# Residual sum on TensorE, its copy on ScalarE, and a reordered head, in a fused attention and expert kernel

## What was changed

The residual sum moves into PSUM: a product of the identity and x opens the attention's bank, the attention's products add to it, and ScalarE, after the next chunk's squares, copies the sum out. The bias split for the key and value projections goes to GpSimd, with the bank's bias products behind all four context products for chunk 0; TensorE's idle products before the first work become 52 instead of 24. The sums of squares of chunks 2 and 3 are made on GpSimd. The copy of keys and values stands ahead of the roots on ScalarE. VectorE takes the statistics of the next input at the end of a step, not at the beginning of the following one.

```diff
+            def split_biases():          # in GpSimd's list; gone from VectorE's
+                pool.wait_ge(bias_loaded, 16)
+                left = bkv_sb[:, :]
+                for r in range(3):
+                    row = slice(32 * r, 32 * r + 1)
+                    order.add(pool.tensor_copy(bkv_rows[row, :], left[row, :]))
+                    order.wait()
+                    if r < 2:
+                        order.add(pool.tensor_copy(bkv_part[:, r, :], left))
+                        order.wait()
+                        order.add(pool.tensor_tensor(bkv_rest[:, r, :], left, bkv_part[:, r, :], ALU.subtract))
+                        order.wait()
+                        left = bkv_rest[:, r, :]
+                pool.sem_inc(bias_ready, 1)
+            def sum_squares(s):          # GpSimd, for s in (2, 3)
+                squares = sq[:, :, :, :].rearrange("p g a (h i) -> p (g a h) i", i=HD)
+                sums_of = ss[:, :, :, :].rearrange("p g a h -> p (g a h)")
+                after(pool, kv_squared, s)
+                order.add(pool.tensor_tensor(fours[:, :, :], squares[:, :, 0:4], squares[:, :, 4:8], ALU.add))
+                order.wait()
+                order.add(pool.tensor_tensor(twos[:, :, :], fours[:, :, 0:2], fours[:, :, 2:4], ALU.add))
+                order.wait()
+                after(pool, kv_rooted, s - 1)
+                order.add(pool.tensor_tensor(sums_of, twos[:, :, 0], twos[:, :, 1], ALU.add))
+                order.wait()
+                pool.tensor_scalar(sums_of, sums_of, L2_EPS * L2_EPS, None, ALU.max).then_inc(norms_ready, 1)
...
@@ ScalarE @@
+            def residual(a):
+                after(act, attended, a)
+                if a >= ROWS_RING:
+                    w = unit_of(a - ROWS_RING)
+                    act.wait_ge(x1_stored[w], 16)
+                    act.wait_ge(rows_sent[w], 16 * scatters(w))
+                act.copy(rows[:, a % ROWS_RING, :, 0:D], ps_o).then_inc(x1_made, 1)
...
                     act.activation(sq[:, :, :, :], ps_kv, ACT.Square).then_inc(kv_squared, 1)
+                if valid(s - 2):
+                    residual(s - 2)
+                if valid(s) and s > 0:
                     after(act, x_turned, s)
                     after(act, q_projected, s - 1)
                     act.copy(xnt[:, :], ps_t).then_inc(xnt_made, 1)
                 if valid(s):
+                    after(act, state_summed, s - 2)
+                    act.copy(kvb[:, s % 2], ps_kv).then_inc(kv_copied, 1)
                     if u is None:
                         roots(s)
-                    after(act, state_summed, s - 2)
-                    act.copy(kvb[:, s % 2], ps_kv).then_inc(kv_copied, 1)
...
@@ VectorE @@
-                dve.tensor_tensor(rows[:, a % ROWS_RING, :, 0:D], x_sb[:, a % RING], ps_o, ALU.add).then_inc(x1_made, 1)
...
-                if valid(n):
-                    stats(n)
...
-                if valid(a):
-                    residual(a)
                 if p1 is not None:
                     experts_of(late, shift_ready)
+                if valid(n + 1):
+                    stats(n + 1)
                 if valid(a):
                     stats2(a)
...
@@ TensorE @@
-            idle_products(24)
+            idle_products(52)
...
+                    pe.wait_ge(x_loaded[unit_of(a)], 16)
+                    after(pe, x1_made, a - 1)
+                    pe.matmul(ps_o[:, :, :], ident[:, :], x_sb[:, a % RING], start=True, stop=False)
                     after(pe, qt_made, a)
                     after(pe, state_made, a)
-                    after(pe, x1_made, a - 1)
...
-                                            start=True, stop=True)
+                                            start=False, stop=g == G - 1)
```

More of the change, by code:

```diff
@@ L42 @@
 UNASKED = SLOT_TILES * EXPERTS // TOP_K * 9 // 8
+POOL_SUMS = (2, 3)
 PAIR = 2
@@ L122, in build @@
         bkv_sb = sb("bkv_sb", [P, 2 * D])
-        bkv_rest = sb("bkv_rest", [P, 2 * D])
-        bkv_part = sb("bkv_part", [P, 3, 2 * D], BF16)
+        bkv_rest = sb("bkv_rest", [P, 2, 2 * D])
+        bkv_part = sb("bkv_part", [P, 2, 2 * D], BF16)
         bkv_rows = sb("bkv_rows", [P, 2 * D], BF16)
@@ L147, in build @@
         sq = sb("sq", [P, G, 2, D])
+        fours = sb("fours", [P, G * 2 * HEADS, 4])
+        twos = sb("twos", [P, G * 2 * HEADS, 2])
         ss = sb("ss", [P, G, 2, HEADS])
@@ L349, in _ @@
             order = Local(pool, pool_order)
+            def split_biases():
[24 more added lines that the diff above has]
+                pool.tensor_scalar(sums_of, sums_of, L2_EPS * L2_EPS, None, ALU.max).then_inc(norms_ready, 1)
             pool.memset(ones[:, :], 1.0).then_inc(ones_made, 1)
+            order.add(pool.memset(bkv_rows[:, :], 0.0))
             order.add(pool.memset(ident[:, :], 0.0))
@@ L380, in _ @@
             pool.drain().then_inc(pads_cleared, 1)
+            split_biases()
+            for s in POOL_SUMS:
+                sum_squares(s)
             def keep_pace(u, pair):
@@ L497, in _ @@
                     act.wait_ge(small_loaded, 16 * 4)
+                if s == 0:
+                    after(act, x_turned, s)
+                    act.copy(xnt[:, :], ps_t).then_inc(xnt_made, 1)
                 if valid(s):
@@ L525, in _ @@
                     act.activation(kv_norm[:, :, :, :], ss[:, :, :, :], ACT.Sqrt).then_inc(kv_rooted, 1)
+                    if s == 0:
+                        norm1(n)
                     after(act, q_projected, s)
@@ L528, in _ @@
                     act.activation(qt[:, s % 2, :], ps_q, ACT.Identity, bias=bq_sb[:, :]).then_inc(qt_made, 1)
-                if valid(n):
+                if valid(n) and s != 0:
                     norm1(n)
@@ L589, in means @@
             def means(s):
-                order.wait("sums 1" if valid(s + 1) else "sums 2")
+                order.wait("sums 2" if valid(s - 2) else "sums 1")
                 for ln in range(2)[norms_of(s)]:
@@ L729, in step @@
                                                 AX.X, ALU.add), "in chunk")
-                if valid(s):
+                if valid(s) and s not in POOL_SUMS:
                     sum_squares(s)
@@ L807, in step @@
                     choices_of(late)
[L809 to L826, removed]
             def low_part(e, which):
@@ L836, in low_part @@
                                       ALU.subtract).then_inc(weights_low, 1)
-            split_biases()
+            stats(0)
             for s in STEPS:
@@ L909, in centre_wi, with turn_input @@
                 pe.matmul(centred(e), centre[:, :], wi_sb[:, e % 2, :], start=True, stop=True).then_inc(wi_centred, 1)
+            def turn_input(n):
+                after(pe, x_normed, n)
+                for g in range(G):
+                    ins = pe.transpose(ps_t[:, P * g:P * (g + 1)], xn[:, n % 2, g, :], ident[:, :])
+                ins.then_inc(x_turned, 1)
             for s in STEPS:
@@ L946, in _ @@
                     after(pe, kv_copied, s)
[L947 to L952, removed]
+                    if n == 0:
+                        for g in range(G):
+                            pe.matmul(ps0[:, 256 * g:256 * (g + 1)], ct_sb[:, 0, P * g:P * (g + 1)], wkv_sb[:, :],
+                                      start=g % 2 == 0, stop=False)
+                        turn_input(0)
+                        pe.wait_ge(bias_ready, 1)
+                        for g in range(G):
+                            ins = pe.matmul(ps0[:, 256 * g:256 * (g + 1)], ones[:, :], bkv_rows[:, :],
+                                            start=False, stop=g % 2 == 1)
+                    else:
+                        for g in range(G):
+                            bank = ps0[:, 256 * g:256 * (g + 1)]
+                            pe.matmul(bank, ct_sb[:, n % RING, P * g:P * (g + 1)], wkv_sb[:, :], start=True, stop=False)
+                            ins = pe.matmul(bank, ones[:, :], bkv_rows[:, :], start=False, stop=True)
                     ins.then_inc(kv_projected, 1)
@@ L1000, in _ @@
                     idle_products(16)
-                if valid(n):
-                    after(pe, x_normed, n)
+                if valid(n) and n > 0:
                     if valid(l):
                         after(pe, x1t_made, l)
-                    elif valid(s):
+                    else:
                         after(pe, xnt_made, s)
-                    for g in range(G):
-                        ins = pe.transpose(ps_t[:, P * g:P * (g + 1)], xn[:, n % 2, g, :], ident[:, :])
-                    ins.then_inc(x_turned, 1)
+                    turn_input(n)
             idle_products(5)
```

## What the kernel has to compute

```python
# attention without softmax, 16 heads of 8, per sequence
qp = layernorm(x) @ Wq.T + bq
kp, vp = ctx @ Wk.T + bk, ctx @ Wv.T + bv
kh, vh = l2_normalize(split(kp)), l2_normalize(split(vp))
kv = einsum('bhsi,bhsj->bhij', kh, vh)
x = x + einsum('bhli,bhij->bhlj', split(qp), kv)
# experts: top 2 of 8, capacity 1280 tokens an expert, hidden width 512
weights = softmax(layernorm(x) @ W_router.T + b_router)
x = x + sum over chosen experts of weight * (relu(layernorm(x) @ W_in[e]) @ W_out[e])
```

## Baseline

| | us |
|---|---|
| median of 3 runs | 392.17 (390.69 to 395.66) |
| the profiled execution | 392.03, span 390.2, mean granted clock of TensorE 0.882 |
| busy: PE, DVE, ACT, POOL | 305.2, 227.4, 217.6, 215.1 |
| attention stage, by the timeline | about 0 to 210 of the span |
| residual on VectorE (L647), 16 times | 11.0, each 0.687 |

### Profiler output for the unedited kernel

The page is one execution under the profiler, slowest core; times in us unless marked ns, Lnnn a source line. Parts: engine busy times, 40 slices in busy tenths (PEclk is TensorE's granted clock), DMA queues, the critical chain, the costliest instruction groups (busy, mean ns, idle before and its releaser), DMA issues. The chain is left out here.

```text
span 390.2 us, 6948 instructions
## 1 busy us (share of the span) xinstructions
PE 305.2 (78%) x2323; PEld 259.3 (66%) x2323; DVE 227.4 (58%) x899; ACT 217.6 (56%) x432; POOL 215.1 (55%) x191
## 2 busy tenths in 40 slices
PE   5888778786696596777986999969898798969800
PEld 4556556664375366456675899969888797969700
DVE  4788877979476765784788555544545263524300
ACT  1978837657284454563443666745756476736500
POOL 3000564166557446365700486868686877858682
PEclk9999969799696696696599999998999899989965
DMA  5703233061341613012015445546474647454342
GB/s 193 278 3 108 68 88 137 9 215 53 95 167 55 197 40 123 30 35 87 16 70 165 110 35 109 83 68 127 47 149 35 157 41 159 35 104 34 29 34 20
DMA packets 23939, 35.21 MB, mean 90 GB/s; under 512 B 4173, under 2 KB 16074, under 8 KB 23904
## 3 DMA queue, kind: packets, MB, share of 16 engines
q0 software_dynamic: 14400, 11.16, 20.0%
q1 hardware_dynamic: 8928, 23.27, 17.8%
q10 hardware_dynamic: 576, 0.33, 0.3%
HBM read 18.82 MB, written 16.66 MB: 91 GB/s over the span
## 5 line engine op out<-in xcount | busy, mean ns | idle before, releaser
L452 POOL DMA_INDIRECT out_dram<-y_sb,token x80 | 123.7, 1547 | 64.3 <-issue 32.8
L413 POOL DMA_INDIRECT slots_dram<-rows,place_no x90 | 87.8, 976 | 103.0 <-DVE place_no L788 47.4
L889 DVE SCALAR_TENSOR_TENSOR hid_lo<-ps,hid_hi 128x1024 fp32r<-128x1024 f32 x39 | 47.8, 1225 | 65.6 <-ACT hid_hi L571 59.9
L1038 PE MATMUL ps<-xgt_hi,wi_hi 128*128 128x256 f32 x160 | 52.8, 330 | 0.8 <-DVE xgt_lo L850 0.8
L949 PE MATMUL ps<-wkv_sb,ct_sb 128*128 128x256 f32 x128 | 42.3, 432 | 9.9 <-ACT kvb L509 6.9
L1047 PE MATMUL ps<-hid_hi,wo_hi 128*128 128x256 f32 x160 | 48.4, 303 | 1.3 <-DVE hid_lo L889 0.7
L1039 PE MATMUL ps<-xgt_lo,wi_hi 128*128 128x256 f32 x160 | 46.3, 289 | 0.0
L1040 PE MATMUL ps<-xgt_hi,wi_lo 128*128 128x256 f32 x160 | 46.2, 289 | 0.0
L1049 PE MATMUL ps<-hid_hi,wo_lo 128*128 128x256 f32 x160 | 45.6, 285 | 0.0
L1048 PE MATMUL ps<-hid_lo,wo_hi 128*128 128x256 f32 x160 | 45.5, 285 | 0.0
L571 ACT ACTIVATE hid_hi<-ps 128x1024 fp32r<-128x1024 f32 x39 | 40.0, 1025 | 4.7 <-PE ps L1040 2.3
(11 more groups left out here) (126 smaller groups left out, 640.0 us busy)
## 6 DMA issues: line engine op xcount, KB each, us to landing
xg<-slots_dram SPq DMA_DIRECT2D x8, 576.0 KB, 4.0
out_dram<-rows SPq DMA_DIRECT2D x7, 576.0 KB, 3.2
x_sb<-x_dram SPq DMA_DIRECT2D x7, 512.0 KB, 5.8
ct_sb<-ctx_t_dram SPq DMA_DIRECT2D x7, 512.0 KB, 8.4
wi_sb<-w_in_dram SPq DMA_DIRECT2D x8, 256.0 KB
wo_sb<-w_out_dram SPq DMA_DIRECT2D x8, 256.0 KB
slots_dram<-rows,place_no POOLq DMA_INDIRECT x90
out_dram<-y_sb,token POOLq DMA_INDIRECT x80
```

Source lines behind the costliest of these rows:

```text
L413: pool.indirect_dma_start(slots[:, :], bass.IndirectOffsetOnAxis(ap=place_no[:, u % PLACES_RING, j:j + 1], axis=0), rows[:, c % ROWS_RING, ...
L452: pool.indirect_dma_start(out_parts, bass.IndirectOffsetOnAxis(ap=token[:, e, j:j + 1], axis=0), y_sb[:, e % 2, j, :], None, compute_op=AL ...
L889: dve.scalar_tensor_tensor(hid_lo[:, i % 2, :], [ps0, ps1][i % 2][:, :], 0.0, hid_hi[:, i % 2, :].bitcast(F32), ALU.max, ALU.subtract).the ...
L1038: pe.matmul(bank, w_hi, xgt_hi[:, i % 2, :], start=True, stop=False)
```

## Timing with the edit

Run time went down by 1.1%.

| | before | after |
|---|---|---|
| median of 20 runs, us | 392.95 | 389.42 (384.31 to 392.99) |
| ratio after to before, 95% interval | | 0.9886 (0.9854 to 0.9917) |
| the profiled execution, us | 392.03 | 390.19 (span 388.4) |
| mean granted clock of TensorE | 0.882 | 0.908 |
| busy PE, DVE, ACT, POOL, us | 305.2, 227.4, 217.6, 215.1 | 309.6, 213.6, 226.3, 225.3 |

The change takes 3.5 us off the median, where 10 us were forecast. The single runs scatter by about 2%, so only differences of several microseconds are read from one trace.

What follows compares the result with a forecast made beforehand. Attention stage, about 12 to 210 us: TensorE nearly full in the first steps, later idle waiting for others at a lower clock. 392 - 18 - 6 - 2 + 17 = 383, put at 382 us for more clock kept; range 369 to 396.

Steps and rivals of the forecast that it cites:

- keys before roots: Attention stage: copying keys first removes TensorE's 2.06 us wait; 2 to 4 us in each of some six chunk pairs, about 18 us.
- VectorE relieved: Attention stage: VectorE loses the 0.69 us residual and moves input statistics out of the routing's way; perhaps 1 us a pair, 6 us.
- head: Before the first squares at 12.02 us: biases on GpSimd and a warm clock bring them 2 us earlier.
- identity products: Attention stage: one added float32 product a chunk, 1.13 us, nearly all on TensorE's path; 16 to 18 us over 16 chunks.
- The wait set aside: Attention stage: a 4.97 us wait ahead of a residual, unexplained by the profile, left as it is, with no gain priced.

## Afterwards

### Why the prediction had the direction right and the size wrong

The forecast was 392 - 18 (keys copied before the roots) - 6 (VectorE relieved) - 2 (head) + 17 (identity products) = 383, rounded to 382 us: 10 us faster. Measured are 3.5 us between the medians, ratio 0.9886 (0.9854 to 0.9917). The runs price the terms:

| term | forecast, us | measured, us |
|---|---|---|
| keys before roots, and VectorE relieved | -24 | about -5 |
| head | -2 | 0 (ratio 1.0002) |
| identity products | +17 | about +1, at most about 4 |

**Main cause.** The gain fell short because the reordering saved 5 us and not 24. It shortens waits between the engines, and those are not what sets the pace of chunks 5 to 15. While GpSimd issues a run of scatters, TensorE's completions reach the other engines late: in the kernel before, four times, VectorE and ScalarE stood idle for 5.0 to 5.5 us for products recorded as over, and went on about 1.5 us after the run's last scatter. With all scatters moved behind the stage these waits are gone and the same chunks 4 to 15 take 108.1 us instead of 142.3, and with the change 101.7 instead of 140.5. The opposite test agrees: without the waits that break the scatters into short runs the kernel after took 432.45 us, 43 us more, its longest waits 9 and 14 us. So 34 us of the stretch were a hold that the change does not touch.

**The step that failed: keys before roots, 18 us, and VectorE, 6 us.** The forecast took one wait of 2.06 us of TensorE and one of 2.44 us of ScalarE, expected the clock to stay up once they were gone, and so priced each of six pairs of chunks at 2 to 4 us. The waits did go. But in the whole kernel before, TensorE waited for the keys only five times, 6.9 us in all. The kernel after with the residual sum left on VectorE has this reordering and took 387.88 us, ratio 0.9864 (0.9795 to 0.9933), and as the head alone brings nothing, both terms together are worth about 5 us. Nor do the scatters hide the rest: with them out of the way too, the reordered steps took 108.3 us for chunks 4 to 15 beside 108.1 without the reordering (one run each), at a granted clock of 0.86 and not 0.91. The clock did not stay up.

**The wait set aside.** The prediction saw a wait of 4.97 us ahead of a residual, said that nothing in the profile explained it, and left it as it was. It was the sign of what sets the pace. ScalarE and VectorE, idle for 5 us, were released within 0.06 us of each other, each for a different product of TensorE that was recorded as over 3.3 and 4.3 us before, and shortly after the last scatter of a run. Two engines freed together by an engine that looks done is a sign that completions are held back.

**The head, 2 us.** It came, 2.1 us by chunk 4, and was lost by chunk 5, where the scatters begin. The kernel before with the new head alone measured 1.0002 (0.9958 to 1.0045): nothing.

**The identity products, 17 us.** Priced at 1.13 us each, as a projection of the same shape took, and put wholly on the path. They did take that long (1.10 us at the full clock, and 2.06 us where the clock was low), but the path hardly grew. Without them, the residual back on VectorE, the kernel took 0.9864 of the time before, with them 0.9886: about 1 us, and no difference clear of the noise. With the scatters out of the way the product even helped, 469.0 against 474.0 us (one run each), with a granted clock of 0.97 against 0.86 in chunks 4 to 15, that is, more of the time at 2.4 GHz and less at 1.2. The Trainium skill ("TensorE: Matmul & The Clock Gate", Part 1: The HAM clock gate) says that activity releases the throttle; these windows agree, TensorE being busy for 94.61 of 101.67 us in the one and 95.42 of 108.28 in the other. The two errors, gains too large by some 20 us and a cost too large by some 15, nearly cancelled: that the forecast time came within 8 us is luck, while the direction was right because the gains, though small, did exceed the cost.

**What stays open.** The runs show that the scatters hold the completions back, not by what: the making of the descriptors on GpSimd, their traffic, or the writes to the slots. Why the reordered steps save nothing in chunks 4 to 15 even without scatters, beyond the lower clock seen there, is open too, and the runs with the scatters moved are single ones. The trace gives TensorE's ends by a model. The Trainium skill ("Perfetto Trace Analysis", Summary: the profiler window per engine type) lists TensorE's reported window as running to an estimated end, and the passing on of semaphores as hidden; this case agrees, with copies that start up to 5.4 us behind such an end; with no scatters in the stage the updates came at most 0.03 us behind it.

### What to carry to other kernels

Before pricing a change inside a stage, ask what gives the stage its beat: here 34 of 142 us hung on an engine with idle time to spare, through what it did to another's completions. One wait read from one pair of chunks is not the price of all pairs: add up the waits of that kind over the stage first (here 6.9 us, where 18 were forecast). An unexplained wait that frees two engines at once is the first thing to explain, not to carry along. Added TensorE work that lands in idle time cost less than its duration here, and in one pair of runs paid for itself in clock; and a saving ahead of such a stretch, the head's 2 us, was lost at its start.

### What the runs showed of the hardware that was not expected

- During a run of indirect scatters by GpSimd (0.97 us each, every 1.27 us) completions of TensorE came late: longest waits of 5.5 and 5.6 us in the two paced kernels, of 14.0 us without pacing, none with no scatters. TensorE's semaphores were updated up to 5.12 us behind the recorded end in the kernel before, and at most 0.03 us with the scatters moved.
- TensorE's issue slowed too: in the unpaced kernel single products of a group that otherwise runs unbroken stood 0.3 to 1.4 us apart, and in the kernel after, at the end of the run of scatters before 101.9 us, 0.3 to 0.5 us.
- Pauses that the kernel itself puts between scatters are worth 43 us here.
- A float32 product of 128x512 added to each chunk, 1.10 us, added about 1 us to the whole with scatters, within the noise, and left it 5.0 us lower without (one run each).
